# Two one-hot compares of a graph layer read their iota values from PSUM

**Trace summary.** One profiled execution on the slowest core, in us unless ns is written; L12 is line 12 of the kernel. 1 busy time (PEld: TensorE's weight loads), 2 busy tenths in 40 slices (PEclk: granted clock), 3 DMA queues, 4 the chain that ended last, 5 costly groups with the idle time before them and its releaser, 6 DMA issues.

```text
span 4368.7 us, 60461 instructions
## 1 busy us (share of the span) xinstructions
PE 3214.9 (74%) x18596; PEld 2742.8 (63%) x18596; DVE 1485.8 (34%) x3303; ACT 1229.6 (28%) x1868; POOL 3160.4 (72%) x3284
## 2 busy tenths in 40 slices
PE   6688888966677776766667777776777667767776
PEld 5442222966676666766666767666766666666766
DVE  3679998422222222222222222222222222222224
ACT  1348986312112121211121212111212121211114
POOL 2777775777777777777777777777777777777775
PEclk9999999988777878688787777777777787778775
DMA  6755553433333333333333333333333333333331
GB/s 190 260 144 140 142 142 85 118 84 83 80 83 84 79 83 80 83 83 79 86 80 83 79 84 83 83 79 83 80 83 82 80 82 81 82 81 82 84 79 58
DMA packets 272677, 416.50 MB, mean 95 GB/s; under 512 B 123090, under 2 KB 132620, under 8 KB 268324
## 3 DMA queue, kind: packets, MB, share of 16 engines
q0 software_dynamic: 103168, 158.67, 19.2%
q1 hardware_dynamic: 163645, 225.42, 17.3%
q10 hardware_dynamic: 5788, 31.64, 2.8%
HBM read 367.92 MB, written 47.51 MB: 95 GB/s over the span
## 4 chain that ended last, share of the span: by engine, by line
POOL 60%; issue 23%; DVE 5%; DMA 4%; ACT 4%; PE 3%; SPq 1%; POOLq 0%; ACTq 0%; DVEq 0%
POOL G L494 60%; ACT rO L600 3%; DVE rO L987 3%; DMA room<-pieces 2%; DMA tabB<-HXb 1%; PE ps L739 1%; PE ps L706 1%; SPq L328 1%; PE ps L759 0%; DVE X L936 0%; PE ps L848 0%; PE ps L780 0%; DMA X<-in_x 0%; DMA tabA<-Hpre 0%; PE ps L789 0%
## 5 line engine op out<-in xcount | busy, mean ns | idle before, releaser
L494 POOL DMA_INDIRECT G<-tabA,idx_all x3224 | 3125.4, 969 | 1159.8 <-issue 1041.0
L789 PE MATMUL ps<-HXb 128*97 128x137 f32 x6448 | 1313.0, 382 | 977.1 <-DVE gacc L1025 971.1
L789 PEld LDWEIGHTS ps<-HXb 128*97 128x97 f32 x6448 | 1203.9, 240 | 1023.3 <-DVE gacc L1025 949.2
L1016 DVE TENSOR_TENSOR Hpre<-ps,G 128x768 f32<-128x768 f32 x353 | 338.1, 958 | 2488.0 <-DMA G<-tabA,idx_all 2196.5
L780 PEld LDWEIGHTS ps<-w3p,rO 97*128 97x128 f32 x6448 | 1097.5, 206 | 85.2 <-issue 42.2
L615 ACT ACTIVATE HXb<-Hpre 128x768 f32<-128x768 f32 x403 | 342.1, 849 | 2696.9 <-issue 2223.8
L780 PE MATMUL ps<-w3p,rO 97*128 97x96 f32 x6448 | 1082.8, 303 | 0.0
L781 PE MATMUL ps<-Bw,rO 120*128 120x96 bf16 x3224 | 687.0, 213 | 0.0
L987 DVE SCALAR_TENSOR_TENSOR rO<-ps,rO 96x1024 f32<-96x1024 f32 x403 | 462.0, 1216 | 2.1 <-ACT rO L600 1.5
L759 PE MATMUL ps<-room,weS 39*96 39x512 bf16 x806 | 403.1, 639 | 72.4 <-DMA room<-pieces 61.3
L608 ACT ACTIVATE rO<-ps 96x1024 f32<-96x1024 f32 x404 | 405.2, 1003 | 136.1 <-PE ps L770 136.1
(11 more groups left out here) (121 smaller groups left out, 820.7 us busy)
## 6 DMA issues: line engine op xcount, KB each, us to landing
dlB<-dloc_rows SPq DMA_DIRECT2D x404, 240.0 KB
G<-tabA,idx_all POOLq DMA_INDIRECT x3224
room<-pieces ACTq DMA_DIRECT2D x101, 288.0 KB
eaS<-pieces SPq DMA_DIRECT2D x404, 72.0 KB
spill<-G SPq DMA_DIRECT2D x50, 384.0 KB, 3.3
Gs<-spill SPq DMA_DIRECT2D x50, 384.0 KB, 3.1
pieces<-X SPq DMA_DIRECT2D x24, 404.0 KB, 3.2
Bw<-tabB SPq DMA_DIRECT2D x403, 22.5 KB
```

The costliest lines, as they stand in the source:

```text
L494: pool.indirect_dma_start(G[:, s % RS, t * C:(t + 1) * C], None, tabA, bass.IndirectOffsetOnAxis(ap=idx_all[:, s * TS + t:s * TS + t + 1], ...
L789: last = pe.matmul(ps[0:C1, 6 + b, 0:HX], HXb[:, b, t, 0:C1], HXb[:, b, t, :], start=(t == 0), stop=(t == TS - 1))
L1016: dve.tensor_tensor(Hpre[:, b, :].rearrange("p (k n) -> p k n", k=2), ps[:, 2 + 2 * b:4 + 2 * b, 0:4 * C], src.rearrange("p (k n) -> p k n ...
```

**Starting point.**

| | before |
|---|---|
| median of 3 runs | 4376.73 us (4374.97 to 4378.51) |
| the profiled execution, its span | 4370.87 us, 4368.7 us |
| busy: TensorE, VectorE, ScalarE, GpSimd | 74%, 34%, 28%, 72% |
| chain of work that ended last | GpSimd 60%, issue 23%, VectorE 5%, DMA 4%, ScalarE 4%, TensorE 3% |
| gathers (L494) | 3224, 3125.4 us busy, 969 ns each; 1159.8 us idle before them |
| `oh` (L1008), f32<-bf16 | 404 of 495 ns |
| `oht` (L1004), bf16<-bf16 | 404 of 483 ns |
| `hpre` (L1016), f32 | 353 of 958 ns from `G` (the spilled ones are another group) |

**Task.**

```python
node_feat = _mlp(x, W_node, b_node, g_node, beta_node)
edge_feat = _mlp(edge_attr, W_edge, b_edge, g_edge, beta_edge)
row, col = (edge_index[0], edge_index[1])
message = jnp.concatenate([x[row], x[col], edge_feat], axis=1)
message = _mlp(message, W_msg, b_msg, g_msg, beta_msg)
agg = jax.ops.segment_sum(message, col, num_segments=node_feat.shape[0])
return agg + node_feat          # then: layernorm(x + this)
```

**Patch.** The iota values are copied into columns 256 to 296 of PSUM banks 6 and 7, once, ahead of the loop. `oh` reads its row of 40 from there, as float32, in place of the bf16 tile in SBUF. `oht` was a compare of a bf16 tile with one scalar per partition; it becomes a compare of two tensors, the second a PSUM column broadcast along the 1024 elements.

```diff
+IW = 256
...
+            for b in range(2):
+                step(dve.tensor_copy(ps[:, 6 + b, IW:IW + W], iota_w[:, :]))
+                step(dve.tensor_copy(ps[:, 6 + b, IW + W:IW + W + 1], iota_p[:, :]))
+
             def oht(s, b, n):
                 dve.wait_ge(dl_in[b], n * 16)
-                dve.tensor_scalar(OHT[:, b, :], dlB[:, b, :], iota_p[0:KB, :], None, ALU.is_equal)\
+                dve.tensor_tensor(OHT[:, b, :], dlB[:, b, :],
+                                  ps[0:KB, 7 - b, IW + W:IW + W + 1].to_broadcast([KB, SE]), ALU.is_equal)\
                     .then_inc(oht_done, 1)
 
             def oh(sup, b):
-                dve.tensor_tensor(HXb[:, b, :, C1:HX], iota_w[:, :].unsqueeze(1).to_broadcast([P, TS, W]),
+                dve.tensor_tensor(HXb[:, b, :, C1:HX], ps[:, 6 + b, IW:IW + W].unsqueeze(1).to_broadcast([P, TS, W]),
                                   dloc[:, bass.ds(sup * TS, TS)].unsqueeze(2).to_broadcast([P, TS, W]), ALU.is_equal)\
                     .then_inc(oh_done, 1)
```

**Predicted.** GpSimd's stream of gathers was taken to set the end. About 2,670 loop gathers, each 17 to 21 ns shorter, save 45 to 56 us, taken as 48, with longer `oht` in VectorE's idle time: 4329 us, within 4312 to 4350.

**Outcome.** New time over old: 0.9874, so faster.

| | before | after |
|---|---|---|
| median (4 runs each) | 4377.62 us (4374.97 to 4380.63) | 4322.02 us (4320.60 to 4325.03) |
| span of the profiled execution | 4368.7 us | 4319.8 us |
| gathers, busy, and mean of one | 3125.4 us, 969 ns | 3065.9 us, 951 ns |
| idle of GpSimd just before gathers | 1159.8 us | 1170.6 us |
| VectorE busy | 1485.8 us | 1777.0 us |

The ratio of the times is 0.9874 (95% interval 0.9857 to 0.9891): the kernel is 55.6 us faster. VectorE works 291 us more and this costs nothing that can be seen; the gathers are 59.5 us shorter in all. With the 10.8 us more of idle before them that is 48.7 us, and the two profiled spans differ by 48.9.

A forecast was written before the change was run, and what follows sets the result against it.

The forecast's parts named there:

- GpSimd's stream of gathers sets the end: In the loop, 779 gathers in a millisecond keep GpSimd busy 748.96 us, one after another with 0.30 us between.
- VectorE's own time is slack: VectorE is busy 228 us of that millisecond; `oht` growing to about 1.2 us falls into some 8 us idle a step.
- a gather waits for the rest of a one-hot less 0.12 us: Gathers starting under a one-hot take 1.23 or 1.31 us, not 0.94; one operand in PSUM should hold up none.
- the time saved per gather: Each loop gather, 961 ns on average, loses 17 to 21 ns; over about 2,670 gathers 45 to 56 us, taken as 48.
- the single access: At its start, a gather seemed to need something the one-hot holds until its end; extra time: the rest less about 0.12 us.
- The strongest way to the other side: PSUM frees nothing; longer `oht` delays gathers 0.58 us instead of 0.09 over 350 steps, adding 170 us: 4547 us; slower 0.06.

**Why the prediction was right, and where it was short.**

The kernel took 4322.02 us where 4329 had been forecast, a gain of 55.6 us for one of 48. The main cause is that one-hots on VectorE no longer hold up gathers on GpSimd: between 1000 and 4000 us the kernel before had 191 gathers of over 0.97 us, 48.8 us in extra, and the changed kernel has none. When `oh` alone took its iota row from SBUF again, as float32 and with nothing else changed but the tile that holds it, 196 gathers were long and the time was back at 4370.86 us.

- That GpSimd's stream of gathers sets the end: right. It is 59% of the chain that ended last after the change, against 60%. In the profiled executions 59.5 us less of gather time, with 10.8 us more of idle, became 48.9 us less of span.
- That VectorE's own time is slack: right. `oht` went from 483 to 1213 ns, where about 1.2 us had been worked out from the 0.95 us that `hpre` takes for 768 elements; VectorE works 291 us more, and the kernel is faster all the same. With the longer `oht` as the only change the kernel took 4371.41 us, no longer than before.
- That a gather waits for the rest of a one-hot less 0.12 us, and for none with an operand in PSUM: shown by runs. With `oht` in the two-operand form but both operands in SBUF, the kernel took 4536.53 us and a gather in every step was longer, by 0.56 us on average. With the same form and length and the second operand in PSUM, none was. The Trainium skill, page "SBUF — State Buffer", section "Who interferes with whom", says that a VectorE instruction with two SBUF inputs contends with a GpSimd instruction that reads SBUF, and one with at most one SBUF input outside the two-port modes does not. These runs agree, 319 lengthened gathers against none.
- The term that was mis-sized is the time saved per gather. The forecast had 17 to 21 ns, 45 to 56 us over the 2,670 gathers taken for the loop, and settled on 48 us, which is 18 ns. The millisecond that this was read from had 961 ns a gather, where 1000 to 4000 us as a whole has 2247.06 / 2331 = 964; after the change it is 2228.53 / 2362 = 943.5. So 20.5 ns go, 55 us over 2,670 gathers, the upper end of that range.
- The step that missed something is the single access: a gather was taken to need something once, about 0.12 us after its start, from a one-hot that is running. With `oht` alone put back to the tensor_scalar the kernel took 4339.61 us, 17.6 us more than the changed one, and 53 of its 98 long gathers ended 0.12 us after an `oht` that had begun 0.40 to 0.57 us after they did. The fast form thus also holds up a gather's end. In the kernel before this was nearly hidden: a gather that `oh` had held up ended 0.82 us after `oh`, and in most steps `oht` ended 0.67 us after `oh`, so the gather came to its end when `oht` was over. Yet 10 of the 191 long gathers there, 2.4 us in extra, fit the end alone, and five of them had no one-hot at their start. The forecast came out near all the same because the change puts both compares on PSUM and so takes away the second delay, which the forecast did not know of, with the first.
- This is also why the parts do not add up. Against the same runs of before, `oh` alone gives 35.8 us, `oht` alone 4.0 us (not clear of the noise), and both together 53.4. A gather that waits for `oh` comes to its end when `oht` is over, so freeing `oht` first gains next to nothing; once `oh` no longer delays it, the fast `oht` does.
- The strongest way to the other side, 4547 us, was that a longer `oht` would still hold up the gathers. Its condition did not hold with the PSUM column. Its price came out near, 4536.53 us with the long `oht` on two SBUF operands, but in part by luck: the forecast priced 0.58 us in each of some 350 steps and kept the waits for `oh` of before; the run had 0.56 us in every step and no wait for `oh`.

One of those five gathers, in the trace before, ends at 2142.60. The `oh` of its step was over at 2141.28, before it began, and the `oht`, which began 0.54 us after it did, ended at 2142.47:

```profile
2140.79 0.49 DVE L1008 TENSOR_TENSOR HXb<-iota_w,dloc 128x320 f32<-128x320 bf16 x1 [2.29 <-PE ps L789]
...
2141.45 1.15 POOL L494 DMA_INDIRECT G<-tabA,idx_all  x1 [0.30 <-issue]
...
2141.99 0.48 DVE L1004 TENSOR_SCALAR rO<-dlB,iota_p 120x1024 bf16<-120x1024 bf16 x1
```

What stays open is the idle of GpSimd: it waits about 2 to 3.5 us once in every 112 gathers, before and after (21 and 22 gaps between 1000 and 4000 us, 49.2 and 58.5 us). The longer `oht` is not what made these gaps grow: with `oht` alone changed, 21 gaps took 49.1 us, and with `oh` alone changed, 59.7. The profile names no releaser, and the cause was not tested. Open too is which property of the one-operand form makes it hold a gather's end, as no run separated its speed from its single tensor operand.

**What to carry to other kernels.**

Where GpSimd's instructions set the end, look in the timeline for those that take longer than their median and see which VectorE instruction ran at their start and at their end; the busy shares don't show it. A VectorE instruction can be worth making two and a half times longer if that keeps it out of GpSimd's way, as long as its engine waits anyway: here one operand in PSUM did it, and the same form with both operands in SBUF made the kernel 3.7% slower. Take such changes together before one is dropped for giving nothing alone: the new `oht` gained nothing clear of the noise by itself, and 17.6 us on top of the new `oh`.

**What the runs showed of the hardware that was not expected.**

- A gather meets VectorE at two moments. The first is about 0.12 us after its start, as a gather that waited ended 0.82 us after the compare instead of 0.94; it was seen against compares with both inputs in SBUF and against the one-operand bf16 compare. The second is near its end and was seen against the one-operand bf16 compare alone: with it, a gather ended 0.12 us after the compare; with a 1.22 us compare of two SBUF operands that began 0.5 to 1.0 us after the gather, it took 0.94 or 0.95 us. The Trainium skill, page "SBUF — State Buffer", section "Who interferes with whom", says that a VectorE instruction with two SBUF inputs takes its second through the read interface that it shares with GpSimd, and it infers that generating descriptors needs the write interface. Two moments, of which the two-operand compare meets the first alone, would fit that; no run here shows which interface is taken.
- The gather does not hold the compare up for its whole length. Where the gather was first, a compare of 0.48 us took 0.55 us (near the gather's start) or 0.62 us (near its end), while the gather of 0.94 us ran on. In the kernel before a gather waited when it began some 0.04 us or more after an `oh` did (176 of them between 1000 and 4000 us); those that began less than that after it, or shortly ahead of it, kept 0.94 us, and the `oh` took up to 0.56 us. The Trainium skill, page "SBUF — State Buffer", section "Who interferes with whom", says that the first to issue gets the shared pair for its whole instruction. For VectorE's side the traces agree (one gather waited 1.15 us for a compare of 1.22 us); for these gathers they show only short holds.
- Reading the broadcast row from PSUM cost `oh` nothing (483 against 495 ns on average, the latter with its own waits for gathers in it).
